# Key weights loaded first, constants made on GpSimd, and the weight fold moved to tick 19

## What was changed

The loads at the start are put in another order: the key weights alone, then the query weights, each with its own semaphore. The identity and the causal mask are made on GpSimd, not loaded. The fold's two matrices are loaded into `res2` once x is transposed, and `fold` and `foldb` go from ticks -2 and -3 to 19 and 21. The row of the value bias is loaded apart from the other two. The tables of the schedule are set anew, value groups joined in pairs among them, and 60 products of zeros stand in place of 39.

```diff
-S_START = (0, 9, 17, 25, 43, 54, 63, 71)
-T_START = (14, 22, 30, 41, 58, 66, 75, 84)
+S_START = (0, 8, 17, 26, 45, 53, 63, 71)
+T_START = (13, 22, 30, 42, 57, 65, 75, 84)
-WARM_UP = 20
-WARM_AFTER = {-19: 6, -5: 1, -2: 1, 6: 4, 7: 1, 14: 1, 17: 1, 19: 2, 20: 1, 21: 1}
+WARM_UP = 14
+WARM_AFTER = {-19: 8, -5: 2, -4: 3, -3: 1, -2: 7, -1: 7, 1: 1, 4: 1, 5: 2, 6: 1, 8: 1, 10: 1, 11: 5, 12: 1, 13: 2, 15: 1, 18: 2}
-    -19: [("xt", 0)], -6: [("k1", 0)], -4: [("k1", 1)], -3: [("q1", 0), ("q1", 1), ("foldb", 0), ("xt", 1)],
-    -2: [("fold", 0)], -1: [("k1", 2), ("k1", 3)], 1: [("v1", 0)], 2: [("q1", 2)], 3: [("q1", 3)], 5: [("v1", 1)],
+    -19: [("xt", 0)], -6: [("k1", 0), ("k1", 1), ("q1", 0)], -5: [("q1", 1)], -3: [("xt", 1)],
+    -1: [("k1", 2), ("k1", 3)], 1: [("q1", 2)], 2: [("v1", 0)], 3: [("q1", 3)], 5: [("v1", 1)],
+    9: [("mt", 0), ("k2", 0)], 11: [("k2", 1)], 17: [("mt", 1)], 19: [("fold", 0)], 21: [("foldb", 0)],
...
-    23: [0, 1], 30: [2, 3], 35: [4], 42: [5], 48: [6], 52: [7], 64: [8], 68: [9], 74: [10, 11], 83: [12], 85: [13],
+    22: [0, 1], 28: [2], 30: [3], 43: [4, 5], 49: [6, 7], 62: [8], 66: [9], 74: [10, 11], 82: [12], 85: [13],
...
-WEIGHTS = [("att", n) for n in (WQ1, WK1, WV1, WK2, WV2, WO2)] + [(m, e) for e in range(E) for m in ("up", "down")]
+WEIGHTS = [("att", n) for n in (WK1, WQ1, WV1, WK2, WV2, WO2)] + [(m, e) for e in range(E) for m in ("up", "down")]
-EARLY_SPLITS = 2
+EARLY_SPLITS = 1
-    -19: [2], -1: [3], 8: [4, 5], 9: [6, 7], 15: [8, 9], 20: [10], 21: [11], 27: [12], 29: [13], 32: [14], 36: [15],
+    -19: [1], -5: [2], -1: [3], 3: [4], 4: [5, 6], 6: [7], 15: [8], 16: [9], 18: [10], 20: [11], 27: [12], 29: [13],
...
-LOADS_AT = {-2: [3], 4: [4], 14: [5], 23: [6], 31: [7], 32: [8], 39: [9], 43: [10]}
-LN1_STATS, LN1_NORM = -6, -2
-CTX_LOAD, GATE_SPLIT, B2_REST = -2, 10, 10
+LOADS_AT = {-5: [2], -4: [3], 5: [4], 15: [5, 6], 20: [7], 28: [8], 43: [9], 57: [10]}
+LN1_STATS, LN1_NORM = -12, -4
+ROWS_LOAD, FOLD_LOAD = -17, 6
+CTX_LOAD, GATE_LOAD = -6, 5
...
-        fold_raw = prob[:, B:B + 2, :].rearrange("p w (c n) -> p w c n", c=C2)
+        fold_raw = res2
...
-            load_weights(0)
-            sp.dma_start(cst[:, 0:P], const[:, 0:P]).then_inc(ident_in, DMA_INC)
+            sp.dma_start(raw_pair(0)[:, WK1], watt[WK1].rearrange("(c p) n -> p c n", p=P)).then_inc(w_in[0], DMA_INC)
             sp.dma_start(bias[:], bcol).then_inc(bias_in, DMA_INC)
+            sp.dma_start(raw_pair(0)[:, WQ1], watt[WQ1].rearrange("(c p) n -> p c n", p=P)).then_inc(queries_in, DMA_INC)
...
+            nc.gpsimd.affine_select(out=cst[:, IDENT:IDENT + P], in_=cst[:, IDENT:IDENT + P], compare_op=ALU.is_equal,
+                                    fill=0.0, base=0, pattern=[[1, P]], channel_multiplier=-1).then_inc(ident_set, 1)
...
-            pe.wait_ge(ident_in, DMA_INC)
+            pe.wait_ge(ident_set, 2)
```

More of the change, by code:

```diff
@@ L44 @@
 EPS = 1e-5
-ROOT = -0.5
+ROOT, MASKED = -0.5, -1e30
 C2 = D // P
@@ L107 @@
 VALUES_AT = {
-    23: [0, 1], 30: [2, 3], 35: [4], 42: [5], 48: [6], 52: [7], 64: [8], 68: [9], 74: [10, 11], 83: [12], 85: [13],
+    22: [0, 1], 28: [2], 30: [3], 43: [4, 5], 49: [6, 7], 62: [8], 66: [9], 74: [10, 11], 82: [12], 85: [13],
     88: [14], 92: [15],
 }
-WEIGHTS = [("att", n) for n in (WQ1, WK1, WV1, WK2, WV2, WO2)] + [(m, e) for e in range(E) for m in ("up", "down")]
+WEIGHTS = [("att", n) for n in (WK1, WQ1, WV1, WK2, WV2, WO2)] + [(m, e) for e in range(E) for m in ("up", "down")]
 ATT_PAIRS = 3
-EARLY_SPLITS = 2
-POOL_SPLITS = {2, 3, 5, 6, 7, 9, 11, 18, 19}
+EARLY_SPLITS = 1
+POOL_SPLITS = {4, 5, 6, 7, 8, 10, 11, 13, 14, 16, 18}
 LOWS_LATER = 1
 SPLITS_AT = {
-    -19: [2], -1: [3], 8: [4, 5], 9: [6, 7], 15: [8, 9], 20: [10], 21: [11], 27: [12], 29: [13], 32: [14], 36: [15],
-    37: [16], 43: [17], 48: [18], 58: [19], 60: [20], 66: [21],
-}
-LOADS_AT = {-2: [3], 4: [4], 14: [5], 23: [6], 31: [7], 32: [8], 39: [9], 43: [10]}
-LN1_STATS, LN1_NORM = -6, -2
-CTX_SPLIT = (2, 3)
-CTX_LOAD, GATE_SPLIT, B2_REST = -2, 10, 10
[L127 to L130, removed]
+    -19: [1], -5: [2], -1: [3], 3: [4], 4: [5, 6], 6: [7], 15: [8], 16: [9], 18: [10], 20: [11], 27: [12], 29: [13],
+    31: [14], 34: [15], 36: [16], 37: [17], 56: [18], 57: [19], 59: [20], 73: [21],
+}
+LOADS_AT = {-5: [2], -4: [3], 5: [4], 15: [5, 6], 20: [7], 28: [8], 43: [9], 57: [10]}
+LN1_STATS, LN1_NORM = -12, -4
+CTX_SPLIT = (2, 6)
+ROWS_LOAD, FOLD_LOAD = -17, 6
+CTX_LOAD, GATE_LOAD = -6, 5
+GATE_SPLIT, B2_REST = 12, 20
+FOLDED_BIAS = 21
+KEYS_FILL = (32, 51)
+RESIDUAL = (27, 31)
+LN2_VAR, LN2_NORM = (84, 95), (87, 97)
 LATE = {
-    ("bw", 0), ("bw", 1), ("foldb", 0), ("hd", 2), ("hd", 6), ("k1", 0), ("k1", 3), ("k2", 0), ("k2", 1), ("mt", 3),
-    ("ot", 2), ("ot", 4), ("ot", 6), ("q1", 1), ("q1", 2), ("q2", 3), ("v1", 0), ("v1", 1), ("v2", 0), ("w2", 9),
-    ("w2", 13), ("wo", 0), ("xt", 1),
+    ("bw", 0), ("bw", 1), ("fold", 0), ("hd", 4), ("hd", 6), ("k1", 0), ("k1", 1), ("k2", 3), ("mt", 1), ("mt", 4),
+    ("ot", 2), ("ot", 6), ("q1", 0), ("q1", 1), ("q1", 2), ("q2", 1), ("v1", 0), ("v2", 1), ("w2", 9), ("w2", 13),
+    ("wo", 0),
 }
@@ L253, in build @@
         q_bias_in, zero_q = sem("q_bias_in"), [sem(f"zero_q{q}") for q in range(B)]
-        ident_in, bias_in = sem("ident_in"), sem("bias_in")
+        ident_set, mask_set, bias_in = sem("ident_set"), sem("mask_set"), sem("bias_in")
+        v_row_in = sem("v_row_in")
         const_in, rows_in, ctx_loaded, fold_in, gate_in, b2_in = (
@@ L257, in build @@
         x_loaded = [sem(f"x_loaded{q}") for q in range(B)]
+        queries_in = sem("queries_in")
         w_in = [sem(f"w_in{j}") for j in range(len(WEIGHTS) // 2)]
@@ L305, in raw_place @@
         def raw_place(n):
-            return raw_pair(n // 2)[:, n % 2]
+            kind, i = WEIGHTS[n]
+            return raw_pair(n // 2)[:, i % 2 if kind == "att" else n % 2]
         def natural(w):
@@ L344, in load_fold @@
             def load_fold():
-                sp.dma_start(fold_raw, watt[WO1T:WQO + 1].rearrange("w (c p) n -> p w c n", p=P)) \
-                    .then_inc(fold_in, DMA_INC)
+                sp.wait_ge(done["xt"], B)
+                for w in range(2):
+                    sp.dma_start(fold_raw[w][:], watt[WO1T + w].rearrange("(c p) n -> p c n", p=P)) \
+                        .then_inc(fold_in, DMA_INC)
             def load_gate():
@@ L414, in _ @@
             load_x(1)
+            sp.dma_start(cst[:, EXPERTS:NCONST], const[:, EXPERTS:NCONST]).then_inc(const_in, DMA_INC)
             load_weights(1)
-            sp.dma_start(cst[:, P:NCONST], const[:, P:NCONST]).then_inc(const_in, DMA_INC)
-            sp.dma_start(rows[:], brow.partition_broadcast(P)).then_inc(rows_in, DMA_INC)
-            load_fold()
             for tick in TICKS:
@@ L434, in _ @@
                     b2_rest()
+                if ROWS_LOAD == tick:
+                    sp.dma_start(rows[:, 0], brow[0].partition_broadcast(P)).then_inc(v_row_in, DMA_INC)
+                if FOLD_LOAD == tick:
+                    load_fold()
                 if CTX_LOAD == tick:
                     load_ctx()
-                    load_weights(2)
+                if GATE_LOAD == tick:
                     load_gate()
+                    sp.dma_start(rows[:, 1:3], brow[1:3].partition_broadcast(P)).then_inc(rows_in, DMA_INC)
                 for j in LOADS_AT.get(tick, ()):
@@ L489, in _ @@
             nc.gpsimd.memset(power[:], ROOT).then_inc(power_set, 1)
+            nc.gpsimd.memset(cst[:, IDENT:IDENT + P], 1.0).then_inc(ident_set, 1)
+            pool.wait_ge(ident_set, 1)
+            nc.gpsimd.affine_select(out=cst[:, IDENT:IDENT + P], in_=cst[:, IDENT:IDENT + P], compare_op=ALU.is_equal,
+                                    fill=0.0, base=0, pattern=[[1, P]], channel_multiplier=-1).then_inc(ident_set, 1)
+            nc.gpsimd.memset(cst[:, CAUSAL:CAUSAL + 2 * P], 0.0).then_inc(mask_set, 1)
+            pool.wait_ge(mask_set, 1)
+            nc.gpsimd.affine_select(out=cst[:, CAUSAL + P:CAUSAL + 2 * P], in_=cst[:, CAUSAL + P:CAUSAL + 2 * P],
+                                    compare_op=ALU.is_ge, fill=MASKED, base=0, pattern=[[-1, P]],
+                                    channel_multiplier=1).then_inc(mask_set, 1)
             set_zero(0, 0)
-            nc.gpsimd.memset(val[0][:], 1.0).then_inc(val_set[0], 1)
             root(ln1, 0)
@@ L496, in _ @@
             root(ln1, 1)
+            nc.gpsimd.memset(val[0][:], 1.0).then_inc(val_set[0], 1)
             set_minus(1, 0)
@@ L535, in weight_high @@
             def weight_high(n):
-                act.wait_ge(w_in[n // 2], DMA_INC)
+                if WEIGHTS[n] == ("att", WQ1):
+                    act.wait_ge(queries_in, DMA_INC)
+                else:
+                    act.wait_ge(w_in[n // 2], DMA_INC)
                 for later, name, count in ((WK2, "k1", 2 * B), (WV2, "v1", B), (WO2, "q1", 2 * B)):
@@ L553, in exponent @@
```

(18 more changed lines are left out.)

## The program it belongs to

```python
n = layernorm(x)
h = mha(n, n, n, Wq1, bq1, Wk1, bk1, Wv1, bv1, Wo1, bo1, causal=True)
x = x + mha(h, ctx, ctx, Wq2, bq2, Wk2, bk2, Wv2, bv2, Wo2, bo2, causal=False)
n = layernorm(x)
s = n @ W_gate + b_gate                      # keep the two largest of 8 as weights w
x = x + sum_e w[e] * (relu(n @ W1[e] + b1[e]) @ W2[e] + b2[e])
```

## Baseline

| | before |
|---|---|
| median of 3 runs | 161.4 us (160.91 to 161.76) |
| profiled execution | 161.39 us |
| its span, slowest core | 159.7 us |
| PE busy | 146.9 us (92%) |
| DVE busy | 108.2 us (68%) |
| ACT busy | 92.7 us (58%) |
| POOL busy | 70.1 us (44%) |
| HBM read | 7.98 MB |

### Profiler output for the unedited kernel

How to read it: one execution, slowest core, us unless ns; L and a number is a source line. 1 busy time by engine, 2 the same in 40 slices (tenths; PEclk the granted TensorE clock), 3 DMA queues, 4 the chain that set the end, 5 groups by cost and what they waited for, 6 DMA issues and landing times.

```text
span 159.7 us, 3414 instructions; the slowest of 8 cores (156.7 to 159.7 us)
## 1 busy us (share of the span) xinstructions
PE 146.9 (92%) x1227; PEld 128.2 (80%) x1227; DVE 108.2 (68%) x327; ACT 92.7 (58%) x186; POOL 70.1 (44%) x88
## 2 busy tenths in 40 slices
PE   6959869888999999979999999999999999999992
PEld 5739668676877887758968775789999999989991
DVE  4466438989979857997898756314855965972444
ACT  7464233456767887736696666786343534736430
POOL 8686954686795942531200001034433430843410
PEclk9999999999999999999999999999999999999998
DMA  3893889965405637651410000000000001000001
GB/s 86 199 297 104 254 258 309 268 213 140 145 15 168 189 116 254 194 165 44 150 54 0 2 4 4 0 0 4 0 0 4 2 0 66 0 4 0 4 0 66
DMA packets 15340, 15.10 MB, mean 95 GB/s; under 512 B 1787, under 2 KB 14427, under 8 KB 15323
## 3 DMA queue, kind: packets, MB, share of 16 engines
q1 hardware_dynamic: 14811, 14.03, 30.3%
q10 hardware_dynamic: 512, 0.85, 1.6%
HBM read 7.98 MB, written 0.52 MB: 53 GB/s over the span
## 4 chain that ended last, share of the span: by engine, by line
PE 54%; DVE 16%; DMA 7%; issue 6%; ACT 6%; POOL 5%; SPq 2%; ACTq 1%; POOLq 1%; DVEq 0%
PE g_bank L899 15%; PE s_bank L1068 8%; PE o_bank L1102 8%; PE t_bank L1081 7%; PE s_bank L899 6%; DMA prob<-in_watt 4%; PE g_bank L909 3%; DMA stack_k<-w_down 3%; DVE mx L716 3%; POOL prob L525 2%; SPq L366 2%; DVE s_bank L723 2%; POOL staging_q L530 2%; DVE sums L813 1%; DVE s_bank L720 1%
## 5 line engine op out<-in xcount | busy, mean ns | idle before, releaser
L556 ACT ACTIVATE prob<-t_bank 128x384 f32<-128x384 f32 (+1 forms) x64 | 32.4, 543 | 12.5 <-PE t_bank L1081 9.4
L1068 PE MATMUL s_bank<-stack_k,stack_q 128*128 128x256 f32 x128 | 28.7, 311 | 3.3 <-DVE mx L723 1.6
L1068 PEld LDWEIGHTS s_bank<-stack_k,stack_q 128*128 128x128 f32 x128 | 19.6, 189 | 9.5 <-DVE mx L723 3.3
L1081 PE MATMUL t_bank<-stack_q,stack_k 128*128 128x256 f32 x128 | 26.1, 292 | 0.0
L716 DVE TENSOR_REDUCE mx<-s_bank 128x2 f32<-128x512 f32 x32 | 20.9, 686 | 2.2 <-PE s_bank L1068 2.0
L530 POOL TENSOR_TENSOR staging_q<-raw_own,staging_q 128x512 fp32r<-128x512 f32 x10 | 12.9, 1292 | 18.7 <-ACT staging_q L632 18.6
L1081 PEld LDWEIGHTS t_bank<-stack_q,stack_k 128*128 128x128 f32 x128 | 19.2, 189 | 2.0 <-ACT prob L556 1.4
L525 POOL TENSOR_SCALAR_AFFINE_SELECT prob<-prob 128x256 f32<-128x256 f32 x32 | 14.0, 453 | 10.9 <-ACT prob L556 10.8
L899 PE MATMUL g_bank<-act_t,w_up 128*128 128x256 f32 x132 | 17.6, 284 | 0.0
L899 PEld LDWEIGHTS g_bank<-act_t,w_up 128*128 128x128 f32 x132 | 16.5, 191 | 0.4 <-issue 0.4
L723 DVE CUSTOM_DVE_ANT_0 s_bank<-s_bank,cst 128x256 f32<-128x256 f32 x32 | 14.9, 465 | 0.0
(11 more groups left out here) (156 smaller groups left out, 284.4 us busy)
## 6 DMA issues: line engine op xcount, KB each, us to landing
stack_k<-w_down SPq DMA_DIRECT2D x24, 128.0 KB, 2.7
sums<-in_w SPq DMA_DIRECT2D x4, 512.0 KB, 3.5
raw_own<-in_w SPq DMA_DIRECT2D x4, 512.0 KB, 3.9
prob<-in_watt SPq DMA_DIRECT2D x3, 512.0 KB, 7.0
stack_q<-staging_q SPq DMA_DIRECT2D x12, 128.0 KB, 2.1
stack_q<-staging_q ACTq DMA_DIRECT2D x3, 256.0 KB, 4.5
stack_q<-staging_q SPq DMA_DIRECT2D x3, 256.0 KB, 4.6
x_in<-in_x SPq DMA_DIRECT2D x2, 256.0 KB, 4.5
```

What stands on the lines that cost most here:

```text
L556: nc.scalar.activation(prob[:, h % HALF, low:], t_bank[n % 2][:, low:], ACT.Exp, scale=HD ** -0.5) \
L1068: return nc.tensor.matmul(s_bank[g % 2][:, c * S:(c + 1) * S], stack_q[q][:, at(h), c * P:(c + 1) * P], stack_k[q][:, at(h), h % 2, :], st ...
L1081: return nc.tensor.matmul(t_bank[n % 2][:, col:col + S], stack_k[u % B][:, at(h), h % 2, c * P:(c + 1) * P], stack_q[u % B][:, at(h), :], ...
```

## On the chip

Slower: a run takes 6.5% more time than it did.

The changed kernel takes 171.7 us (median of 4 runs, 170.96 to 173.16) against 161.46 us for the kernel before in the same runs: 1.065 times, interval 1.057 to 1.073. Nothing of the forecast gain is seen. Ratios leave out disturbed runs (one die at a lower clock, or over 1.5% above the fastest), medians do not; the runs of before that stood beside the later kernels had medians of 161.86 to 162.09 us.

What follows compares the result with a forecast made beforehand. The prediction took the first scores' wait for the first sequence's keys as the bound, with everything later queued behind. Start -3.0, queue +0.3 and fold +0.9 sum to -1.8 us, so 159.6 us, range 157.4 to 161.3.

Steps and rivals of the forecast that it cites:

- contention only at the key copies in front: At the start, key copies follow closer behind the loads of context and weights: 0.3 us taken off the gain for the queue.
- joined value groups and moved splits count as zero: In the schedule's tables, joining value groups and moving splits was counted as neither gain nor loss.
- the fold in the middle, 0.9 us: Fold moved to tick 19, where TensorE is busy 9.73 of 10 us: a loss of 0.9 us.
- half of 1.7 us: Fold work of 1.02 and 1.89 us less 1.2 us of dropped warming leaves 1.7 us, half hidden behind VectorE.
- the start, 3.0 us less 0.3: Loading key weights alone starts key products near 8.8 us, 3.0 us earlier on the path, less 0.3 us for the queue.
- five dropped around the fold: Around the fold at tick 19, five warming products of about 0.24 us each are dropped, giving 1.2 us of room.
- The way named for a slower kernel: Key copies queue behind the context load, no gain in front, 1.7 us of fold paid: 163.1 us; chance of slower 0.13.

## Review

### Why the prediction was wrong

The forecast was 159.6 us; the kernel took 171.7 us against 161.5 us. The main cause is a part of the change that the forecast did not price at all: two of the three rows of biases are no longer loaded at the start but about 1 us ahead of the first copy of the maxima, the 8 KB DMA that puts row maxima into the stacked queries and that TensorE waits for. All 128 partitions read the same 2 KB; this load of 256 KB takes 3.2 to 6.9 us, and the copy took 4.7 to 9.7 us, against 1.8 to 3.6 us in the kernel before. With the same bytes at the same place, read from 128 copies in HBM, the kernel took 166.6 us; with the rows back at the start, 167.2 us. That is about half of the loss; the other half is the tables, the fold and what stands around the first copy.

- **Missed: what the loads moved to the middle do to the small copy.** The forecast looked for contention only at the key copies in front. On core 3 the copy took 8.46 us, TensorE stood 4.61 us, and in the stretch from 36 to 42 us the granted clock averaged 0.77. The rows make the difference between the cores: they landed at 36.0 to 36.3 us on the four slow cores and at 32.0 to 32.9 us on the others. The megabyte of expert weights and fold matrices issued just behind the copy has a part too: the copy took 1.7 us with all these loads behind it, 1.8 to 3.8 us with the rows alone ahead of it, and 3.9 to 6.8 us with the megabyte alone beside it. With the rows back at the start it still took 3.6 to 5.3 us; a kernel with the megabyte moved away as well was not run. Moving loads behind the copy did not help: with all of them behind it the kernel took 174.2 us, as the rows then held up the expert weights (11.10 us on one core), and ScalarE stood on those ahead of the exponents. The Trainium skill ("DMA: Bandwidth & Descriptors", section "Queues, rings and completion order") says that the semaphore of a DMA is only counted up after every earlier write of the same DMA engine, across its queues. With the rows alone in front of the copy and nothing behind it the trace agrees: rows landed at 34.05 us and the copy at 34.09 us on one core, 32.22 and 32.33 us on another. Why the rows are slow on some cores and not on others stays open.
- **Wrong: "joined value groups and moved splits count as zero".** With the rows at the start, the tables of before from tick 22 on gave 2.6 us by the medians (167.2 to 164.6 us), 1.1 us by the fastest runs; with the rows in the middle they gave 1.5 us. In the profiled executions the part from the second copy of the maxima to the end took 122.7 us with the new tables and 120.9 us with the old (middle of the eight cores), 1.8 us. In the chain of waits after, stretches of DMA, GpSimd and ScalarE stand where before only TensorE and VectorE stood. Which entry costs what was not tried.
- **Too low: the fold in the middle, 0.9 us.** The forecast let half of 1.7 us hide behind VectorE. With rows and tables put back, the stretch that holds the fold grew from 5.35 to 7.02 us on core 5, 1.67 us, and by about as much on six other cores: next to nothing hid. This is read from two traces; a run with the fold alone put back was not made.
- **Right in kind, too large: the start, 3.0 us less 0.3.** x does set the pace. But the forecast read the start from core 6 of the kernel before, whose key products began at 12.03 us; on the eight cores they began at 10.07 to 12.09 us, and now begin at 8.99 to 9.78 us, 1.3 us earlier in the middle. The forecast also left out the queries: the last key copies landed 1.7 us earlier in the middle of the cores, the last query copies only 0.7 us, and these now come last (on core 3 5.07 us after the issue). The first scores start at 20.04 to 20.97 us on the eight cores instead of 20.46 to 22.52 us; the middles of the eight differ by 1.0 us.
- **Not priced: products of zeros behind the first scores.** The forecast counted five dropped around the fold and the additional ones only ahead of the first scores. The new table puts two back at tick 18, and with rows and tables put back twelve stand between the first two copies of the maxima on core 5, where two stood in the kernel before, at about 0.24 us each. How many of them only fill waits was not tried.
- **The way named for a slower kernel**, key copies that land as late as before and a fold paid in full, stopped at 163.1 us. The fold was paid in full, but the main delay sat one DMA later than the key copies.

The sum, from the runs: with rows and tables put back the kernel takes 164.6 us, 2.6 us more than before, and the traces show in it the start (-1.1 us to the first copy), the stretch between the first two copies (+1.6) and the part behind, with the fold (+1.6). These are differences between the middles of eight cores, so they need not add up exactly. The tables add 1.5 to 2.6 us and the rows 4.5 to 5.6 us by the medians, depending on which is put back first; together this is the 9.7 us between 162.0 and 171.7 us by construction. What lengthens the stretch between the copies (the megabyte beside the first, or the products of zeros) stays open.

### What to carry to other kernels

When a schedule moves loads, look at every small DMA that an engine waits for and ask what will be in the queues at that moment, not only whether the bytes fit. A row that all partitions read from one place can be dear for its size (here 256 KB took up to 7.5 us, and at most 3.7 us from 128 places): load it where nothing small stands behind it, or keep it in HBM once per partition. Putting a wait ahead of such a load only moved the delay to the next transfer here. And read a start from all cores, not from the slowest alone: here its gain was 3.0 us on paper and 1.0 us in the middle of the eight.

### What the runs showed that I had not expected

- 256 KB read from one 2 KB took 5.5 to 7.5 us with only 32 KB issued ahead of it and a megabyte behind, the same 256 KB from 128 places 2.9 to 3.7 us, also with a megabyte behind.
- How slow it is differs between cores of one execution, 3.2 us on one and 6.9 us on another, and the slow cores change in part from run to run.
- After the wait of 4.61 us the products of scores took 0.63 us, at a granted clock of 0.50 (1.2 GHz), where they take 0.40 us at the upper level. Timeline after, core 3 and then core 2:

```profile
40.63 0.63 PE L1093 MATMUL s_bank<-stack_k,stack_q 128*128 128x256 f32 x2
```

```profile
36.26 0.40 PE L1093 MATMUL s_bank<-stack_k,stack_q 128*128 128x256 f32 x2
```
